# One stacked lane fewer, smaller context stores, and another order of score and table products in a relative-position attention kernel

## The edit

The stack gets 7 lanes (112 partitions): the lane of zeros is neither written nor loaded, and the table products contract over 112 partitions. The context of four heads is stored by five DMAs (16 rows of each head, and one of the four sum rows) in place of one of 128 rows. TensorE issues the scores of quarter 1 directly behind those of quarter 0, ahead of the context product; the table products of a head, before in quarters 0 and 1, are now in quarters 0 and 2, and ScalarE's copies of them follow.

```diff
-LANES = P // HD
+LANES = SLOTS + 1
+STACKED = LANES * HD
...
-    tabs = sb("tabs", [P, 2, NH, TW], BF16)
-    stack = sb("stack", [P, SR, SH, SW], BF16)
+    tabs = sb("tabs", [STACKED, 2, NH, TW], BF16)
+    stack = sb("stack", [STACKED, SR, SH, SW], BF16)
...
+    STORES = GH + 1
...
             def store_ctx(b, g):
                 settled(sp, ctx_kept, NG * b + g + 1, passed)
                 to = d_ctx[b, g] if g >= 0 else d_ctx[b - 1, NG + g]
-                sp.dma_start(to, ctx_sb[:, g % 2]).then_inc(ctx_out, 16)
+                for j in range(GH):
+                    sp.dma_start(to[j * CROW:j * CROW + HD], ctx_sb[j * CROW:j * CROW + HD, g % 2]).then_inc(ctx_out, 16)
+                sp.dma_start(to[HD::CROW], ctx_sb[HD::CROW, g % 2]).then_inc(ctx_out, 16)
...
                     n, m = NH * b + hh, hh + LEAD
+                    scores(n, hh, 0)
+                    scores(n, hh, 1)
+                    if not early(b, hh, TURN + GH):
+                        k, at = (hh - TURN) % GH, hh - TURN - (hh - TURN) % GH - GH
+                        context(n - TURN - k - GH, b - 1 if at < 0 else b, at % NH // GH, k)
                     for t in range(QT):
-                        scores(n, hh, t)
-                        if t == 0 and not early(b, hh, TURN + GH):
-                            k, at = (hh - TURN) % GH, hh - TURN - (hh - TURN) % GH - GH
-                            context(n - TURN - k - GH, b - 1 if at < 0 else b, at % NH // GH, k)
+                        if t >= 2:
+                            scores(n, hh, t)
                         if not early(b, hh, TURN):
                             turn(n - TURN, (hh - TURN) % NH, t)
-                        if t < 2 and not (last and m >= NH):
-                            for part in (2 * t, 2 * t + 1):
+                        if t % 2 == 0 and not (last and m >= NH):
+                            for part in (t, t + 1):
                                 tables(n + LEAD, b + m // NH, m % NH, part)
...
-                        if t < 2 and not (last and m >= NH):
-                            for part in (2 * t, 2 * t + 1):
+                        if t % 2 == 0 and not (last and m >= NH):
+                            for part in (t, t + 1):
                                 keep_tables(n + LEAD, m, part)
```

More of the change, by code:

```diff
@@ L168, in project @@
     extra = sb("extra", [P, LANES - SLOTS, SW], BF16)
-    extra_set, extra_zero = sem("p_extra_set"), sem("p_extra_zero")
+    extra_set = sem("p_extra_set")
     xT = io["xT"]
@@ L251, in _ @@
                 pool.wait_ge(t_const, 1)
-                nc.gpsimd.memset(extra[:, 1:], 0.0).then_inc(extra_zero, 1)
-                pool.wait_ge(extra_zero, 1)
                 pool.wait_ge(t_dve, 3)
@@ L399, in _ @@
             sp.wait_ge(extra_set, 1)
-            sp.wait_ge(extra_zero, 1)
             def body(i, last):
@@ L748, in load_tabs @@
             part = (SIDE_B if w == 0 else SIDE_A)[j]
-            eng.dma_start(tabs[j::LANES, w], d_tab[w, part].rearrange("(h d) x -> d h x", d=HD)
+            eng.dma_start(tabs[j:STACKED:LANES, w], d_tab[w, part].rearrange("(h d) x -> d h x", d=HD)
                           ).then_inc(const_in, 16)
@@ L834, in _ @@
                 store_ctx(B - 1, g)
-            sp.wait_ge(ctx_out, 16 * NG * B)
+            sp.wait_ge(ctx_out, 16 * STORES * NG * B)
         @block.gpsimd
@@ L988, in keep_context @@
                 after(act, pv_done, GH * (NG * b + g + 1))
-                after(act, ctx_out, 16 * (NG * b + g))
+                after(act, ctx_out, 16 * STORES * (NG * b + g))
                 nc.scalar.activation(ctx_sb[:, g % 2], m_ctx[:], ACT.Identity).then_inc(ctx_kept, 1)
```

## What the kernel has to compute

```python
h = einsum('bhid,oi,od->bho', x, weighted_sum, weight)           # (32, 512, 256)
q, k, v = heads of layernorm(h) @ Wq, Wk, Wv                     # 16 heads of 16
scores = einsum('bhqd,bhkd->bhqk', q, k) / scale                 # 512 x 512 a head
c2p = take_along_axis(einsum('bhqd,hpd->bhqp', q, pos_k), clip(rel + 64, 0, 127))
p2c = take_along_axis(einsum('bhkd,hpd->bhkp', k, pos_q), clip(-rel + 64, 0, 127))
scores = scores + c2p / scale + swapaxes(p2c) / scale            # rel: log-bucketed distance
ctx = einsum('bhqk,bhkd->bhqd', softmax(scores), v)
h = h + ctx @ Wo + bo
# then a mixture of 8 experts, each on its 512 best tokens
```

## Baseline

| | |
|---|---|
| median of 3 runs | 4799.11 us (4798.88 to 4802.52) |
| the profiled execution | 4799.33 us, span 4797.6 us |
| PE busy | 4515.0 us (94%) |
| DVE busy | 3473.5 us (72%) |
| ACT busy | 2665.3 us (56%) |
| POOL busy | 1835.0 us (38%) |
| HBM read / written | 753.82 MB / 781.21 MB |

### One profiled run, no edit

The page is one execution under the profiler, slowest core; times in us unless marked ns, Lnnn a source line. Parts: engine busy times, 40 slices in busy tenths (PEclk is TensorE's granted clock), DMA queues, the critical chain, the costliest instruction groups (busy, mean ns, idle before and its releaser), DMA issues. The chain is left out here.

```text
span 4797.6 us, 91805 instructions
## 1 busy us (share of the span) xinstructions
PE 4515.0 (94%) x29902; PEld 3228.5 (67%) x30332; DVE 3473.5 (72%) x9116; ACT 2665.3 (56%) x5083; POOL 1835.0 (38%) x4431
## 2 busy tenths in 40 slices
PE   6999999689999999999999999999999997887899
PEld 5777777367777777767777677776777765774566
DVE  3333333289989988888889988898898886876511
ACT  1222222267777777777777777777777773441121
POOL 1222222244444444444444444444444442330032
PEclk9999999799999999999999999999999998987699
DMA  5888888899999999999999999999999995662033
GB/s 167 279 279 280 279 280 279 262 399 394 393 392 396 395 398 393 394 392 394 393 395 394 394 395 394 393 393 394 392 394 393 393 383 186 222 214 89 8 95 83
DMA packets 610805, 1540.36 MB, mean 321 GB/s; under 512 B 50724, under 2 KB 270292, under 8 KB 544724
## 3 DMA queue, kind: packets, MB, share of 16 engines
q1 hardware_dynamic: 601430, 1523.26, 85.3%
q0 software_dynamic: 6144, 8.52, 1.0%
q10 hardware_dynamic: 2816, 3.41, 0.3%
HBM read 753.82 MB, written 781.21 MB: 320 GB/s over the span
## 5 line engine op out<-in xcount | busy, mean ns | idle before, releaser
L984 ACT ACTIVATE a_probsT<-a_ps_m_t 128x512 f32<-128x512 f32 x2048 | 1227.4, 607 | 827.3 <-PE a_ps_m_t L924 827.3
L1046 DVE CUSTOM_DVE_ANT_1 a_scored<-a_ps_m_s,a_bias 128x512 f32<-128x512 f32 x2048 | 1399.8, 684 | 294.6 <-PE a_ps_m_s L915 280.5
L924 PE MATMUL a_ps_m_t<-a_ident,a_scored 128*128 128x128 f32 x8192 | 1256.6, 276 | 0.5 <-ACT a_probsT L984 0.5
L924 PEld LDWEIGHTS a_ps_m_t<-a_ident,a_scored 128*128 128x128 f32 x8192 | 934.9, 141 | 433.2 <-DVE a_scored L1053 431.2
L978 ACT ACTIVATE a_skew_in<-a_ps_m_tab 128x512 f32<-128x512 f32 x2048 | 1126.5, 615 | 61.5 <-PE a_ps_m_tab L901 36.1
L1053 DVE TENSOR_SCALAR a_scored<-a_scored,a_top_of 128x512 f32<-128x512 f32 x2048 | 1032.0, 524 | 0.0
L870 POOL TENSOR_SCALAR_AFFINE_SELECT a_bias<-a_bias 128x128 f32<-128x128 f32 (+2 forms) x2560 | 969.1, 405 | 35.1
L861 POOL COPY a_bias<-a_high 128x128 f32<-128x128 f32 (+1 forms) x1024 | 358.7, 380 | 1568.5 <-DMA a_bias<-d_skew 1568.5
L915 PE MATMUL a_ps_m_s<-a_ident,a_bias 128*128 128x128 f32 x5120 | 895.0, 273 | 21.6 <-ACT a_skew_in L978 0.2
L915 PEld LDWEIGHTS a_ps_m_s<-a_ident,a_bias 128*128 128x128 f32 x5120 | 688.7, 141 | 177.9 <-issue 1.0
L901 PE MATMUL a_ps_m_tab<-a_tabs,a_stack 128*128 128x256 bf16 x4096 | 709.4, 276 | 73.7 <-DMA a_ident<-in_ident 31.9
(11 more groups left out here) (196 smaller groups left out, 3633.4 us busy)
## 6 DMA issues: line engine op xcount, KB each, us to landing
d_skew<-a_skew_in SPq DMA_DIRECT2D x512, 1024.0 KB, 8.2
a_bias<-d_skew SPq DMA_DIRECT2D x512, 896.0 KB, 9.4
a_stack<-d_stack SPq DMA_DIRECT2D x256, 512.0 KB, 10.0
p_xt<-in_xT SPq DMA_DIRECT2D x31, 2048.0 KB, 10.5
d_stack<-p_extra SPq DMA_DIRECT2D x64, 512.0 KB, 3.2
d_ctx<-a_ctx_sb SPq DMA_DIRECT2D x128, 256.0 KB, 8.6
d_stack<-p_part_q SPq DMA_DIRECT2D x64, 384.0 KB, 3.1
d_stack<-p_part_k SPq DMA_DIRECT2D x64, 384.0 KB, 3.6
```

What stands on the lines that cost most here:

```text
L924: mm = pe.transpose(m_t[:, k % 2, t * P:(t + 1) * P], scored[:, hh % SCORED, t, k * P:(k + 1) * P], ident[:])
L984: nc.scalar.activation(turned_at(hh // GH, hh % GH, k), m_t[:, k % 2], ACT.Exp, scale=SCALE).then_inc(turned, 1)
L1046: nc.vector.tensor_tensor_reduce(split(scored[:, hh % SCORED, t]), split(m_s[:, t % 2]), extra, 1.0, -3.0e38, ALU.add, ALU.max, top_of[:, ...
```

## A guess before measuring

The prediction took the DMA floor of 5.77 us a head in the attention stage as the limit: 82 us less at best, minus some 25 us for delays, leaves 57 us gained, 4742 us, range 4695 to 4790 us.

## On the chip

New time over old: 1.034, so slower.

The kernel after takes 4963.69 us (median of 4, 4947.67 to 4979.08) against 4800.82 us for the kernel before on the same chip (4798.88 to 4804.19): 1.034 times as long, 95% interval 1.0324 to 1.0357. The change loses about 163 us where 57 were expected to be gained.

A forecast was written before the change was run, and what follows sets the result against it.

The forecast's parts named there:

- TensorE and VectorE on one side and the DMA engines on the other stand almost level, and both must give way: Attention stage, 5.93 us a head: TensorE busy 98%, VectorE 89%, DMA engines always at 393 GB/s; the change touches both sides.
- The order takes most of the waits for scores away: Attention stage: most of VectorE's 0.53 us a head waiting for scores goes, and most of TensorE's 0.33 us for table copies.
- The 5.5 us a head that the order was to bring: Attention stage: shorter waits for scores and table copies alone would bring a head from 5.93 to about 5.5 us.
- The DMA floor falls by 2.7% with the bytes, at an unchanged rate: Attention stage: 62 KB a head less of 2330 kB lowers the DMA time to 5.77 us a head, which is the limit.
- the 82 us of gain: Attention stage: 0.16 us a head less over 512 heads, the most the change could gain.
- Four more DMAs and the later tables cost some 25 us: Attention stage: extra DMAs every fourth head hold up the bias read, later tables delay the skewed write; some 25 us off.
- The sentence on the slower side: Bias read delayed over 1 us every fourth head; VectorE waits 0.3 us a head beyond the gain, about 4830 us; slower 0.09.

## Afterwards

### Why the prediction was wrong

The prediction was 4742 us (4695 to 4790), faster at 0.83; the kernel takes 4963.69 us against 4800.82.

**The main cause.** SyncE issues DMAs one after another, and splitting one context store into five holds its queue for 3.7 us on average, once in four heads, ahead of the DMA that reads a head's bias from HBM (a single store held it for 0.75 us in the changed kernel with one store). That read's data come late, and VectorE waits for the bias blocks made from them: 1.84 us in the head whose read stands behind the stores, 0.58 to 0.95 us in the other three. Keeping every DMA of the changed kernel and only letting the bias read go ahead of the stores brought the 1.84 us to 0.91 and the kernel to 4846.15 us, 118 of the 163 us lost. Going back to one store gave 4860.64 us (103 us). Adding four DMAs of 1 KB each, to a tensor that nobody reads, to that one store gave 4999.55 us: it is the issues, not the bytes.

**The second cause.** Loading the stack over 112 partitions in place of 128 makes its DMA packets dearer: 2,048-byte packets took 103 ns on average when only the stack was narrowed to 7 lanes, and 87 ns before. That narrowing alone cost 42 us. The changed kernel with its stack loaded over 128 partitions took 4902.28 us, 61 us less although it moved 32 KB a head more; on top of the new order the narrowed stack cost 59 us. Why the packets are dearer was not tried.

The Trainium skill, "DMA: Bandwidth & Descriptors", section "The descriptor swizzle", says that in a transfer of 128 partitions each DMA engine writes one SBUF port of its own. By the rule for the number of engines in the Trainium skill, "DMA: Bandwidth & Descriptors", section "Why a DMA increments its semaphore by 16 and not by 1", 112 rows also go to 16 engines, which would be 7 rows each. The Trainium skill, "SBUF — State Buffer", section "Door 1: The DMA port swizzle", gives 8 partitions to each port, and 7 rows an engine can't match these groups. Two engines taking turns at a port would agree with the packets of 2,048 bytes when only the stack was narrowed, whose 95th percentile was 164 ns at a median of 84 ns, but no run here shows a port.

No kernel was run with both causes taken out. An estimate, from the 4846.15 us with the read first and the 61 us that the full load gave back in the changed kernel, is 4785 us, which would be 16 us faster than before and not the 57 that were forecast.

Step by step:

- *TensorE and VectorE on one side and the DMA engines on the other stand almost level, and both must give way.* Borne out in part: easing the first side alone gained nothing, and no run shows a gain from easing both. The new order alone gave 4802.14 us against 4803.17: VectorE's wait for scores fell from 242.2 to 89.9 us in 2700, its wait for bias blocks rose from 20.3 to 151.1, and the DMA engines moved 393 GB/s against 394.
- *The order takes most of the waits for scores away.* Right in kind: 13.2 us of 242.2 are left in the changed kernel. It holds only because the tables moved too; with the early scores but the tables left in quarters 0 and 1 the changed kernel took 5180.33 us, VectorE waiting 1.5 us a head for scores. The 5.5 us a head that the order was to bring were not seen: a head took 2700/454 = 5.95 us with the order alone, and TensorE's own busy time, 98% of 5.93 us, already stood at 5.8 us, which the prediction did not weigh. What was missed is the price: the order also moved the skewed write back, up against the bias read. SyncE had waited 371.7 us of 2700 for a free bias buffer and with the order alone waits 0.6 us, so issuing ahead of the read is no longer hidden. The same five stores cost 45 us when they were the only change, 103 us on top of the new order and the narrowed stack, and 100 us on top of the new order with the stack loaded in full: it is the order that made them dearer.
- *The DMA floor falls by 2.7% with the bytes, at an unchanged rate.* This step failed, and with it the 82 us of gain that it stood for. It took the packets' price as unchanged without a reason. The bytes did fall: 363 GB/s x 6.25 us = 2269 kB a head against 394 x 5.93 = 2336, 2.9% less. But the DMA engines, as busy as before at 1.01, moved 363 GB/s, and narrowing the stack alone, half of the saving, lost 42 us where its share of the 82 would have been 42 us of gain. A byte count is a floor only if packets cost the same.
- *Four more DMAs and the later tables cost some 25 us.* The mechanism of the stores was right and its size wrong: they cost 103 us, while what the later tables cost was not separated from the rest of the order, which as a whole took 4802.14 us. The sentence on the slower side named just this, a bias read late by over 1 us with no slack in its latency: behind the five stores the data come 7.44 us after the previous head's, and 6.29 us with the read first. Its sum doesn't hold as it is written, though. A wait of 0.3 us a head beyond the gain is 154 us over 512 heads, which ends at about 4953 us and not at 4830. That the corrected figure lies near the measured time is partly luck: the stores make 103/512 = 0.20 us a head of the loss, and the rest is the dearer loads, which the prediction did not have. VectorE's wait for bias blocks rose by 1.0 us a head in all, of which 0.33 us is there with the order alone (151.1/454).

The Trainium skill, "Perfetto Trace Analysis", section "What "DMA-bound" means", counts the issuing sequencer as the limit when its track is solid with DMA issues. In this case's trace the track is far from solid, and issuing still cost time: in the changed kernel SyncE waited 1677.4 us of 2700 for ScalarE's copies, and what stood ahead of one read cost over 100 us.

### What to carry to other kernels

Before splitting a DMA to save bytes, look in the issuing queue at what stands behind it: if that is a read with no slack, each further issue (0.5 to 0.8 us on average here for DMAs of 4 to 16 rows) delays it; put the small ones in the time in which the queue waits for something else. A reordering that only moves waits from one partner to another gains nothing, and it may eat the slack that made other costs invisible; look at the queue's own waits too. And count the packets' time beside the bytes when a full 128-partition transfer is trimmed: the full one can be the cheaper.

### What the runs showed of the hardware

- Loading 448 KB over 112 partitions took longer to land than 512 KB over 128: 10.8 against 10.0 us (the stack narrowed and nothing else, against before), with packets of 2,048 bytes at 103 against 87 ns.
- Issuing a DMA of 16 rows x 64 bytes held SyncE's queue as long as one of 16 rows x 2 KB: 0.77 us on average in the kernel with the small DMAs, 0.76 us in the kernel after. A DMA of four rows held it 0.51 us.
- The DMA share doesn't tell that the engines work well: it was 1.01 at 394 GB/s (before) and at 363 GB/s (after).
